# Second MLP matrix one step later, and new orders on TensorE, VectorE, GpSimd and ScalarE, in four spectral-attention layers

## The chip, the cores and the metric

One Trainium2 chip, one core. The time is the device time of one execution in microseconds. TensorE does the matmuls and transposes, ScalarE activations, VectorE and GpSimd elementwise work, SyncE issues DMAs. The engines run side by side and wait for each other on semaphores.

## The reference

The input is 4096 tokens of 256 channels. Four layers run over them, then a tail (top-1 expert layer, gated Toeplitz block, mixture MLP), which the change leaves alone. One layer, cut to what matters:

```python
h = layernorm(x, ln1)
q, k, v = split(h @ aw + ab)                       # 16 heads of 16
qk = hamilton(quat(q), quat(k)); p = hamilton(qk, quat(v))
# quat(x) = [x, difference along tokens, roll along heads, cos x]
a = ifft(fft(p) * filter).real[..., 0] * modulation # kernel: head transform, factors, back
x = x + a @ pw + pb
h = layernorm(x, ln2)
x = x + gelu(h @ fw + fb) @ mw + mb                # 256 -> 1024 -> 256
```

## The kernel before

The layers are in `attention`. The tokens are cut into NC = 8 chunks of 512, and the four layers make NG = 32 pieces of work g = layer x 8 + chunk. One loop over steps n = -3 to 35 (`STEPS`) stands in the program of every engine. In a step several pieces are in flight at different stages, and the order of the stages within a step is written out by hand for each engine; an engine works strictly in its own order.

What a step n does, by stage:
- `qkv(n, i)`, i = 0 to 5 (L341): the projections of piece n (two for each of q, k, v), each four matmul records of 128x512 into one of two PSUM banks, C[i % 2]. ScalarE evacuates each in `evac(n, i)` (L466, L467, L470), VectorE takes the fraction in `frac(n, i)` (L671) out of the same bank, and only then projection i + 2 may write it.
- the quaternion product of piece n - 1: 22 numbered operations on VectorE (`op`, L745) in two double banks `acc` and `tot`, fed by GpSimd with `tp`, `tm` (L577) and ten products `tu` in three buffers. GpSimd also takes the differences `dif` (L646) of piece n. Operation 1 reads tm and tp, both in SBUF; operations 10 and 16 also have both inputs in SBUF. Operation 21 writes tm and 22 reads it; the next step's `tm` product waits for 22.
- `r(n - 2)` (L357), the head transform into the banks D[0], D[1], `filtered` on VectorE (L694), `back(n - 2)` (L365 bias, L377) and two residual adds (`add`, L686).
- for piece n - 3 the first MLP matrix: transposes `t2` (L292), split in two parts by ScalarE (L509) and VectorE (`low2`, L679), `fc(n, f)` for f = 0 to 7 (L399 to L401) in the banks C, `gelu(f)` (L529), and the second MLP matrix `mp(n, b)`, b = 0, 1 (L365 bias, L418, 64 matmul records of 128x256) into D[b], with two more residual adds.
- `t1(n + 1)`, the transposes for the next step's projections.
- LayerNorm statistics on VectorE (`stats`, L657, L661) for kind 0 (input), 1 (first norm) and 2 (second norm); GpSimd turns them into scale and offset in `rstd` (L568 to L574), ScalarE applies them (L481).

Once a layer (n = 3, 11, 19, 27) the first MLP matrix is split into two parts: TensorE's `fold` (L325) puts the LayerNorm offset through the matrix into acc, VectorE's `split_fc` reads it (L700) and makes `fc_lo` (L703), ScalarE makes `fc_hi` (L498). Operation 1 comes behind this on VectorE in such a step.

TensorE's order in a step is: projections 0, 1; fold; t2; projections 2, 3; r; projections 4, 5; back; fc 0 to 3; t1; fc 4 to 7; mp 0, 1. Below, step means one n, and a plain step one without the fold. SyncE issues the loads of the weights, the filter and the rolled copies `rol` of q, k, v (L231 to L233), in its own order.

Of the kernel before, what the change touches and what calls it, by code (L numbers as in the profile page):

```python
# [15 lines left out]
L = 4  # L16
# [64 lines left out]
def attention(nc, d, x, ident, pair, bank, order, filled):  # L81

    with ExitStack() as ctx:
# [203 lines left out]
        def _(pe):  # L287
# [116 lines left out]
            def mp(n, b):  # L404
                g = n - 3
# [3 lines left out]
                if on(n + 1):  # L409
                    after(pe, s["t1_act"], 2 * (n + 1) + 1 + b)  # L410
                else:
                    after(pe, s["res1"], 2 * min(n - 2, NG - 1) + 1 + b)
                    after(pe, s["lo2"], 2 * g + 1 + b)
# [10 lines left out]
            for n in STEPS:  # L424
                if on(n):
                    qkv(n, 0)
                    qkv(n, 1)
                if on(n - 3) and n % NC == 3:
                    fold(n)
                if on(n - 3):  # L430
                    t2(n - 3)
                if on(n):
                    qkv(n, 2)
                    qkv(n, 3)
                if on(n - 2):
                    r(n - 2)
                if on(n):
                    qkv(n, 4)
                    qkv(n, 5)
                if on(n - 2):  # L440
                    back(n - 2)
                if on(n - 3):
                    for f in range(FC // 2):
                        fc(n, f)
# [4 lines left out]
                if on(n - 3):  # L449
                    for f in range(FC // 2, FC):  # L450
                        fc(n, f)
                    mp(n, 0)
                    mp(n, 1)

        @block.scalar
        def _(act):
# [35 lines left out]
            for n in STEPS:  # L492
                if on(n - 3) and n % NC == 3:
# [6 lines left out]
                if on(n):  # L500
                    evac(n, 0)
                    evac(n, 1)
# [7 lines left out]
                if on(n):  # L510
                    for i in range(2, 6):
                        evac(n, i)
# [43 lines left out]
        def _(pool):  # L556
# [40 lines left out]

            for n in STEPS:
                if 0 <= n + 3 < NC:
                    rstd(n + 3, 0)  # L600
                if on(n - 1):
                    g = n - 1
                    slot = g % 2
                    b, c = views(g)
                    pool.wait_ge(s["carry"], g + 1)
                    after(pool, s["ham_step"], OPS * (g - 1) + 4)
                    times(tp[:, :, :], ring[:, 1, :, slot, :], ring[:, 2, :, slot, :]).then_inc(s["tp_pool"], 1)
# [15 lines left out]
                if on(n - 2):  # L623
                    rstd(n - 2, 2)
                if 1 <= n + 1 < L:
                    l = n + 1
                    pool.wait_ge(s["later_in"], 32 * l)
                    after(pool, s["turned_out"], 16 * (l - 1))
                    for k in range(EH):
                        for j in range(3):  # L630
# [985 lines left out]
```

## Time and profile before

| | us |
|---|---|
| median of 3 runs | 2769.37 (2767.53 to 2771.38) |
| profiled execution | 2771.24, span 2769.5 |
| TensorE busy | 2365.1 (85%) |
| VectorE busy | 1683.4 (61%) |
| GpSimd busy | 1404.3 (51%) |
| ScalarE busy | 1170.7 (42%) |
| last matmul of the layers begins | 1812.70, 7.07 long |

The first 1820 us of the span are the layers, the rest the tail. The profile says what each engine did when (a timeline, in which neighbouring instructions of one kind are merged), how long it stood idle ahead of an instruction, and which engine released it. Busy times of TensorE are modelled: the next group can begin before the row's duration is over, so distances between starts are what adds up.

### The profile page before, as it was taken

The page shows a single profiled execution, that of the slowest core. Times are in us where ns is not written, and L with a number is a line of the kernel's source. Part 1 is how long each engine was busy: PE and PEld are TensorE (multiplying, and loading weights), DVE is VectorE, ACT ScalarE, POOL GpSimd, SP SyncE. Part 2 cuts the span into 40 slices and gives each one's busy share as a digit, 9 for nine tenths or more (in the row PEclk, how much of TensorE's full clock was granted, in tenths as well). Part 3 has the DMA queues.
Part 4 walks back from the last instruction along what each step waited for, and adds up shares of the span by engine and source line. Part 5 has one row for each costly group of instructions (what it writes and reads, how often), then busy time and mean ns, then how long its engine had stood idle before and what let it go on. Part 6 is the DMA issues. An engine that isn't in the chain of part 4 may idle for free. (4 is left out here: it accounts for less than half of the span.)

```text
span 2769.5 us, 29472 instructions
## 1 busy us (share of the span) xinstructions
PE 2365.1 (85%) x9260; PEld 1688.8 (61%) x9261; DVE 1683.4 (61%) x2667; ACT 1170.7 (42%) x2005; POOL 1404.3 (51%) x1023
## 2 busy tenths in 40 slices
PE   4568989989989998998998998868998997199997
PEld 3245656656656666656665665767776776066665
DVE  3787787777777777777778778353776442122222
ACT  4455565555555555555555553221001331033332
POOL 2866766765776765775766776150222221511111
PEclk9779999999999999999999999966999997599999
DMA  5211211221211221111121111040001000631110
GB/s 168 65 50 39 69 44 53 69 69 46 69 39 58 69 69 46 54 53 50 54 61 38 38 46 38 0 119 0 1 1 61 1 1 31 226 110 47 49 44 26
DMA packets 106414, 150.42 MB, mean 54 GB/s; under 512 B 30076, under 2 KB 64048, under 8 KB 105520
## 3 DMA queue, kind: packets, MB, share of 16 engines
q1 hardware_dynamic: 99632, 127.80, 15.4%
q0 software_dynamic: 6656, 21.05, 2.1%
q8 instruction: 66, 1.08, 0.2%
q14 instruction: 60, 0.49, 0.1%
HBM read 83.46 MB, written 26.62 MB: 40 GB/s over the span
## 5 line engine op out<-in xcount | busy, mean ns | idle before, releaser
L745 DVE TENSOR_TENSOR double<-double,tu 128x1024 f32<-128x1024 f32 x320 | 393.4, 1229 | 212.1 <-POOL tu L577 197.9
L341 PE MATMUL bank<-xt,at_w 128*128 128x512 f32 x768 | 385.7, 635 | 78.8 <-DVE cosv L671 72.6
L418 PE MATMUL bank<-mp_w,hid 128*128 128x256 f32 x2048 | 452.4, 379 | 0.0
L418 PEld LDWEIGHTS bank<-mp_w,hid 128*128 128x128 f32 x2048 | 388.9, 190 | 53.5
L466 ACT ACTIVATE cosv<-bank,bt 128x512 f32<-128x512 f32 x192 | 131.2, 683 | 472.6 <-PE bank L341 451.9
L341 PEld LDWEIGHTS bank<-xt,at_w 128*128 128x128 f32 x768 | 142.9, 199 | 284.1 <-DVE cosv L671 157.6
L568 POOL TENSOR_SCALAR var_eps<-mv 128x4 f32<-128x4 f32 x72 | 17.2, 239 | 486.7 <-DVE mv L661 484.0
L529 ACT ACTIVATE hid<-bank,fcb 128x512 f32<-128x512 f32 x256 | 176.3, 690 | 146.6 <-PE bank L401 145.5
L399 PE MATMUL bank<-xt_hi,fc_hi 128*128 128x512 f32 x512 | 215.8, 421 | 18.8 <-DVE cosv L671 16.1
L401 PE MATMUL bank<-xt_hi,fc_lo 128*128 128x512 f32 x512 | 201.1, 393 | 0.0
L400 PE MATMUL bank<-xt_lo,fc_hi 128*128 128x512 f32 x512 | 200.9, 392 | 0.0
L1348 POOL DMA_INDIRECT out<-rows,toki x40 | 39.0, 975 | 284.2 <-DVE rows L1565 268.6
L1258 POOL TENSOR_SCALAR ve<-mv 128x4 f32<-128x4 f32 x24 | 9.8, 408 | 339.2 <-DVE mv L1366 339.1
L686 DVE TENSOR_TENSOR x<-x,bank 128x512 f32<-128x512 f32 x128 | 84.6, 682 | 158.7 <-PE bank L418 155.1
L671 DVE SCALAR_TENSOR_TENSOR cosv<-bank,cosv 128x512 f32<-128x512 f32 x192 | 130.9, 682 | 66.1 <-ACT bank L470 66.0
L1553 DVE COPY hid<-double 128x512 f32<-128x512 f32 x80 | 51.5, 686 | 179.9 <-PE double L1141 179.9
L1155 PE MATMUL bank<-arena,hid 128*128 x640 | 149.8, 388 | 2.5 <-ACT hid L1236 2.5
L1141 PE MATMUL double<-arena,hid 128*128 x320 | 147.1, 603 | 1.7 <-ACT hid L1228 1.2
L365 PE MATMUL bank<-brow,sel 128*128 128x512 f32 x128 | 70.0, 547 | 78.4 <-DVE ham L694 53.5
L470 ACT ACTIVATE bank<-cosv,magic 128x512 f32<-128x512 f32 x192 | 132.9, 692 | 6.2
L399 PEld LDWEIGHTS bank<-xt_hi,fc_hi 128*128 128x128 f32 x512 | 96.5, 189 | 59.7 <-DVE cosv L671 28.6
L481 ACT ACTIVATE xn<-x,nb,rs 128x256 f32<-128x256 f32 x256 | 132.1, 587 | 1.1 <-POOL nb L574 1.1
(223 smaller groups left out, 5234.8 us busy)
## 6 DMA issues: line engine op xcount, KB each, us to landing
rol<-ring SPq DMA_DIRECT2D x96, 448.0 KB, 3.4
filt<-c_filter SPq DMA_DIRECT2D x32, 512.0 KB, 4.0
order<-c_fill SPq DMA_DIRECT2D x40, 258.0 KB, 3.1
arena<-L_ffn_W SPq DMA_DIRECT2D x8, 1024.0 KB, 6.2
arena<-L_ffn_W POOLq DMA_DIRECT2D x8, 1024.0 KB, 7.7
rol<-ring SPq DMA_DIRECT2D x192, 32.0 KB, 3.0
rows<-order SPq DMA_DIRECT2D x40, 130.0 KB, 2.1
rows<-order SPq DMA_DIRECT2D x40, 128.0 KB, 2.2
```

The source lines that it names most:

```text
L341: mm = pe.matmul(C[i % 2], at_w[:, k, j, P * e:P * e + P], xt1[:, k, :], start=(k == 0), stop=(k == EH - 1))
L399: pe.matmul(C[f % 2], hi, xt2_hi[:, k, :], start=(k == 0), stop=False)
L400: pe.matmul(C[f % 2], hi, xt2_lo[:, k, :], start=False, stop=False)
L401: mm = pe.matmul(C[f % 2], lo, xt2_hi[:, k, :], start=False, stop=(k == EH - 1))
L418: mm = pe.matmul(D[b][:, t * E:(t + 1) * E], hid[:, f, at:at + P], mp_w[:, f, :], start=False, stop=(t == 1 and f == FC - 1))
L466: A(to, C[i % 2], ACT.Identity, scale=TURN, bias=bt[:, l, i:i + 1])
L470: A(C[i % 2], to, ACT.Identity, bias=magic[:, 0:1]).then_inc(s["w_act"], 1)
L481: ins = A(to(t), xc[:, g % NC, t, :], ACT.Identity, scale=rs[i][:, t:t + 1], bias=nb[i][:, t:t + 1])
L529: A(hid[:, f, :], C[f % 2], ACT.Gelu, bias=fcb[:, f:f + 1]).then_inc(s["gelu"], 1)
L745: V.tensor_tensor(o, i0, i1, f).then_inc(s["ham_step"], 1)
L1141: mm = pe.matmul(bank[1 + q][:, :], xn_t[:, k, :], w1[:, bass.ds(e, 1), k, 512 * q:512 * q + 512].rearrange("p x f -> p (x f)"), start=(k ...
L1155: mm = pe.matmul(bank[5][:, 0:E], h_t[:, f, :], w2[:, bass.ds(e_down, 1), f, :].rearrange("p x n -> p (x n)"), start=(f == 0), stop=(f == ...
```

## The change

mp is moved one step later: mp(n) now works on piece n - 4 and stands between projections 1 and 2. TensorE's order in a step becomes: projections 0, 1; mp 0, 1; projections 2, 3; fold; t2; projections 4, 5; r; fc 0, 1; back; fc 2, 3; t1; fc 4 to 7. ScalarE puts evacuations 0 to 3 ahead of the second norm's split, and the making of fc_hi behind evacuation 1. On VectorE operations 1 to 4 come first (behind the fold and split in the steps that have them, with 5 to 8), then the fractions 0 and 1 and the MLP's residual adds between later operations, fraction 2 behind operation 11, low2 behind fraction 3, filtered behind fraction 5; the statistics of kind 1 move from the step's begin to its end from n = 5 on. On GpSimd tp is made at the end of the step before, the turning of later weights comes ahead of tm, and both small chains `rstd` go behind all products. SyncE's text stays. The diff, cut in places and moved left by eight columns:

```diff
...
     def mp(n, b):
-        g = n - 3
+        g = n - 4
         if b == 0:
             after(pe, s["gelu"], FC * (g + 1))
             after(pe, s["mp_in"], 16 * (g // NC + 1))
-        if on(n + 1):
-            after(pe, s["t1_act"], 2 * (n + 1) + 1 + b)
+        if on(n):
+            after(pe, s["t1_act"], 2 * n + 1 + b)
         else:
-            after(pe, s["res1"], 2 * min(n - 2, NG - 1) + 1 + b)
+            after(pe, s["res1"], 2 * min(n - 3, NG - 1) + 1 + b)
             after(pe, s["lo2"], 2 * g + 1 + b)
         bias(b, g, 1)
         for t in range(2):
...
         if on(n):
             qkv(n, 0)
             qkv(n, 1)
+        if on(n - 4):
+            mp(n, 0)
+            mp(n, 1)
+        if on(n):
+            qkv(n, 2)
+            qkv(n, 3)
         if on(n - 3) and n % NC == 3:
...
         if on(n):
-            qkv(n, 2)
-            qkv(n, 3)
-        if on(n - 2):
-            r(n - 2)
-        if on(n):
             qkv(n, 4)
             qkv(n, 5)
         if on(n - 2):
+            r(n - 2)
+        if on(n - 3):
+            fc(n, 0)
+            fc(n, 1)
+        if on(n - 2):
             back(n - 2)
         if on(n - 3):
-            for f in range(FC // 2):
-                fc(n, f)
+            fc(n, 2)
+            fc(n, 3)
         if on(n + 1):
             t1(n + 1)
         if n == 0:
...
         if on(n - 3):
             for f in range(FC // 2, FC):
                 fc(n, f)
-            mp(n, 0)
-            mp(n, 1)
 @block.scalar
 def _(act):
...
     for n in STEPS:
+        if on(n):
+            evac(n, 0)
+            evac(n, 1)
         if on(n - 3) and n % NC == 3:
             l = n // NC
             act.wait_ge(s["fc_in"], 64 * (l + 1))
...
         if on(n):
-            evac(n, 0)
-            evac(n, 1)
+            evac(n, 2)
+            evac(n, 3)
         if n == 3:
             act.wait_ge(s["turned_out"], 16 * (L - 1))
         if on(n - 3):
...
                 after(act, s["fc_pe"], FC * (n - 3))
                 A(xt2_hi[:, e, :], D[e], ACT.Copy).then_inc(s["t2_act"], 1)
         if on(n):
-            for i in range(2, 6):
-                evac(n, i)
+            evac(n, 4)
+            evac(n, 5)
             carry(n)
         if 0 <= n + 3 < NC:
             act.wait_ge(s["rs0_pool"], n + 4)
...
             pool.wait_ge(s["ham_step"], OPS * (k // 10) + used[k % 10])
         times(tu[(10 * g + u) % 3][:, :, :], p, q).then_inc(s["tu_pool"], 1)
+    def first_product(g):
+        slot = g % 2
+        pool.wait_ge(s["carry"], g + 1)
+        after(pool, s["ham_step"], OPS * (g - 1) + 4)
+        times(tp[:, :, :], ring[:, 1, :, slot, :], ring[:, 2, :, slot, :]).then_inc(s["tp_pool"], 1)
+
     for n in STEPS:
         if 0 <= n + 3 < NC:
             rstd(n + 3, 0)
+        if 1 <= n + 1 < L:
+            l = n + 1
+            pool.wait_ge(s["later_in"], 32 * l)
+            after(pool, s["turned_out"], 16 * (l - 1))
+            for k in range(EH):
+                for j in range(3):
+                    ins = V.tensor_copy(turned_here[:, k, j].rearrange("p (a h d) -> p a h d", a=4, d=HD),
+                                        later_w[k].rearrange("p a (h j d) -> p j a h d", j=3, d=HD)[:, j])
+            ins.then_inc(s["later_pool"], 1)
         if on(n - 1):
             g = n - 1
-            slot = g % 2
             b, c = views(g)
-            pool.wait_ge(s["carry"], g + 1)
-            after(pool, s["ham_step"], OPS * (g - 1) + 4)
-            times(tp[:, :, :], ring[:, 1, :, slot, :], ring[:, 2, :, slot, :]).then_inc(s["tp_pool"], 1)
             pool.wait_ge(s["dif_pool"], 2 * (g + 1))
             after(pool, s["ham_step"], OPS * g)
             if g == 0:
...
             product(g, 3, b[3], c[3])
             product(g, 4, b[2], c[0])
             product(g, 5, b[3], c[1])
-        if on(n - 2):
-            rstd(n - 2, 2)
-        if 1 <= n + 1 < L:
-            l = n + 1
-            pool.wait_ge(s["later_in"], 32 * l)
-            after(pool, s["turned_out"], 16 * (l - 1))
...
-            ins.then_inc(s["later_pool"], 1)
-        if on(n - 1):
             product(g, 6, b[1], c[3])
             product(g, 7, b[1], c[2])
-        if on(n + 2):
-            rstd(n + 2, 1)
-        if on(n - 1):
             product(g, 8, b[2], c[1])
             product(g, 9, b[3], c[0])
         if on(n):
...
                 after(pool, s["tu_pool"], 10 * (n - 1) + 7 + j)
                 V.tensor_tensor(dif[:, j - 1, :, :], a_view(j, n % 2), before_view(j, n % 2),
                                 ALU.subtract).then_inc(s["dif_pool"], 1)
+            first_product(n)
+        if on(n - 2):
+            rstd(n - 2, 2)
+        if on(n + 2):
+            rstd(n + 2, 1)
 @block.vector
 def _(dve):
...
         mul, plus, minus = ALU.mult, ALU.add, ALU.subtract
-        add(n - 4, 1, "mp_pe", "res2")
+        splits = on(n - 3) and n % NC == 3
         if 0 <= n + 3 < NC:
             dve.wait_ge(x_got[n + 3], 16)
             stats(n + 3, 0)
-        if on(n + 2):
             after(dve, s["n0_act"], min(n + 3, NC))
-            stats(n + 2, 1)
-        frac(n, 0)
-        splits = on(n - 3) and n % NC == 3
-
-        def first_op():
+            stats(n + 2, 1) if on(n + 2) else None
+
+        def begin():
             if on(g):
                 dve.wait_ge(s["tm_pool"], g + 1)
             op(1, acc, tm[:, :, :], tp[:, :, 0:CW], minus)
+            op(2, acc, acc, None, plus, 0)
+            op(3, acc, acc, None, minus, 1)
+            op(4, tot, acc, tp[:, :, 1:CW + 1], plus)
         if not splits:
-            first_op()
+            begin()
+        frac(n, 0)
+        add(n - 4, 0, "mp_pe", "res2")
+        if not splits:
+            op(5, acc, acc, None, plus, 2)
         frac(n, 1)
+        if not splits:
+            op(6, tot, tot, qs, mul)
+            op(7, acc, acc, tm[:, :, :], plus)
+            op(8, acc, acc, None, plus, 3)
+        add(n - 4, 1, "mp_pe", "res2")
         if splits:
             split_fc(n // NC)
             dve.wait_ge(s["fold_dve"], n // NC + 1)
-            first_op()
-        low2(n - 3, 0)
-        low2(n - 3, 1)
-        op(2, acc, acc, None, plus, 0)
-        op(3, acc, acc, None, minus, 1)
-        op(4, tot, acc, tp[:, :, 1:CW + 1], plus)
-        frac(n, 2)
-        op(5, acc, acc, None, plus, 2)
-        op(6, tot, tot, qs, mul)
-        frac(n, 3)
-        op(7, acc, acc, tm[:, :, :], plus)
-        op(8, acc, acc, None, plus, 3)
-        filtered(n - 2)
+            begin()
+            op(5, acc, acc, None, plus, 2)
+            op(6, tot, tot, qs, mul)
+            op(7, acc, acc, tm[:, :, :], plus)
+            op(8, acc, acc, None, plus, 3)
         op(9, tm[:, :, :], acc, q0, mul)
...
         op(10, acc, k0, v2, mul)
+        op(11, tot, tot, tm[:, :, :], minus)
+        frac(n, 2)
+        op(12, acc, acc, None, plus, 4)
+        frac(n, 3)
+        low2(n - 3, 0)
+        low2(n - 3, 1)
+        op(13, acc, acc, None, plus, 5)
         frac(n, 4)
-        op(11, tot, tot, tm[:, :, :], minus)
-        op(12, acc, acc, None, plus, 4)
+        op(14, acc, acc, None, minus, 6)
         frac(n, 5)
-        op(13, acc, acc, None, plus, 5)
-        add(n - 2, 0, "back_pe", "res1")
-        add(n - 2, 1, "back_pe", "res1")
-        if on(n - 2):
-            stats(n - 2, 2)
-        op(14, acc, acc, None, minus, 6)
+        filtered(n - 2)
         if on(g):
...
         op(18, acc, acc, None, plus, 7)
+        add(n - 2, 0, "back_pe", "res1")
+        add(n - 2, 1, "back_pe", "res1")
+        if on(n - 2):
+            stats(n - 2, 2)
         op(19, acc, acc, None, minus, 8)
         op(20, acc, acc, None, plus, 9)
         if on(g):
...
         if on(g):
             after(dve, s["back_pe"], 2 * g)
         op(22, ham[:, :, :], tot, tm[:, :, :], minus)
-        add(n - 3, 0, "mp_pe", "res2")
+        if on(n + 2) and n + 3 >= NC:
+            after(dve, s["n0_act"], NC)
+            stats(n + 2, 1)
         if n == -1:
...
```

## Rows read from the trace of the kernel before

**Rows 1.** Windows: us; busy PE, PEld, DVE, ACT, POOL; PE clock, DMA share, GB/s.
```profile
812.20:863.50 51.30, 46.74 (x181) 32.15 (x180) 38.89 (x52) 29.08 (x44) 36.50 (x23) 1.00 0.22 67
```

**Rows 2.** Timeline of TensorE, one plain step: start, us, work, idle before, releaser.
```profile
849.13 0.50 PE L365 MATMUL bank<-brow,sel 128*128 128x512 f32 x1 [0.78 <-ACT hid L529]
...
856.62 7.07 PE L418 MATMUL bank<-mp_w,hid 128*128 128x256 f32 x32
863.53 3.60 PE L341 MATMUL bank<-xt,at_w 128*128 128x512 f32 x8
866.96 1.04 PE L292 MATMUL bank<-ident,xn 128*128 128x128 f32 x8
868.27 1.98 PE L341 MATMUL bank<-xt,at_w 128*128 128x512 f32 x4 [0.28 <-DVE cosv L671]
...
872.24 3.60 PE L357 MATMUL bank<-ham,heads 128*128 128x512 f32 x8
...
878.94 1.98 PE L341 MATMUL bank<-xt,at_w 128*128 128x512 f32 x4 [1.01 <-DVE cosv L671]
882.60 0.50 PE L365 MATMUL bank<-brow,sel 128*128 128x512 f32 x1 [1.68 <-DVE ham L694]
...
888.73 0.50 PE L399 MATMUL bank<-xt_hi,fc_hi 128*128 128x512 f32 x1 [0.56 <-DVE cosv L671]
...
900.52 0.50 PE L365 MATMUL bank<-brow,sel 128*128 128x512 f32 x1 [0.78 <-ACT hid L529]
```

**Rows 3.** Timeline of VectorE, the same step.
```profile
871.48 2.55 DVE L745 TENSOR_TENSOR double<-double,tu 128x1024 f32<-128x1024 f32 x2
...
889.72 1.27 DVE L686 TENSOR_TENSOR x<-x,bank 128x512 f32<-128x512 f32 x2
891.09 1.41 DVE L657 BATCH_NORM_STATS2 stat<-x 128x6 f32<-128x256 f32 x4
...
897.32 1.23 DVE L745 TENSOR_TENSOR double<-double,tu 128x1024 f32<-128x1024 f32 x1 [4.37 <-POOL tu L577]
```

**Rows 4.** Timeline of GpSimd, the same step.
```profile
893.04 0.23 POOL L568 TENSOR_SCALAR var_eps<-mv 128x4 f32<-128x4 f32 x1 [13.45 <-DVE mv L661]
...
894.89 2.40 POOL L577 TENSOR_TENSOR tu<-dif,cosv 128x1024 f32<-128x1024 f32 x1
```

**Rows 5.** Timeline of GpSimd, step 4: tm and the second product behind it.
```profile
239.72 2.35 POOL L577 TENSOR_TENSOR tm<-dif 128x1024 f32<-128x1024 f32 x1
...
244.32 3.34 POOL L577 TENSOR_TENSOR tu<-cosv,rol 128x1024 f32<-128x1024 f32 x1
```

**Rows 6.** Timeline of VectorE, step 4: operation 1.
```profile
242.10 3.35 DVE L745 TENSOR_TENSOR double<-tm,tp 128x1024 f32<-128x1024 f32 x1 [4.12 <-POOL tm L577]
```

**Rows 7.** Timeline of TensorE, four places behind a pause.
```profile
246.10 3.78 PE L341 MATMUL bank<-xt,at_w 128*128 128x512 f32 x4 [6.08 <-DVE cosv L671]
...
1752.68 3.67 PE L357 MATMUL bank<-ham,heads 128*128 128x512 f32 x8 [1.67 <-DVE xt_lo L679]
...
2135.20 1.04 PE L1019 MATMUL double<-ident,rows 128*128 128x128 f32 x8
2138.91 8.86 PE L1081 MATMUL bank<-arena,hid 128*128 128x256 f32 x32 [2.68 <-DVE hid L1449]
```

**Rows 8.** Windows behind the first of these pauses, columns as in rows 1.
```profile
246.00:250.00 4.00, 3.90 (x5) 1.83 (x6) 3.86 (x6) 0.08 (x1) 4.00 (x3) 0.50 0.00 0
250.00:254.00 4.00, 4.00 (x8) 1.50 (x8) 3.96 (x5) 1.88 (x3) 4.00 (x2) 0.72 0.01 2
```

**Rows 9.** Timeline of TensorE, begins of step 11 and step 12.
```profile
598.93 3.60 PE L341 MATMUL bank<-xt,at_w 128*128 128x512 f32 x8
...
658.11 3.60 PE L341 MATMUL bank<-xt,at_w 128*128 128x512 f32 x8
```

**Rows 10.** Groups by line, 300 to 1700 us: the fold of three steps (busy, mean ns).
```profile
L325 PE MATMUL double<-ln,fc_whole 128*128 128x1 f32 x96 | 14.7, 287 | 2.7 <-DMA ln<-L_attn_ln_b 2.7
```

**Rows 11.** Timeline of VectorE, step 11: fc_lo.
```profile
610.00 2.48 DVE L703 SCALAR_TENSOR_TENSOR fc_lo<-fc_whole,ln,fc_hi 128x1024 fp32r<-128x1024 f32 x2
```

More of the change, by code:

```diff
@@ L622, in _ @@
                     product(g, 5, b[3], c[1])
-                if on(n - 2):
-                    rstd(n - 2, 2)
-                if 1 <= n + 1 < L:
-                    l = n + 1
-                    pool.wait_ge(s["later_in"], 32 * l)
-                    after(pool, s["turned_out"], 16 * (l - 1))
-                    for k in range(EH):
-                        for j in range(3):
-                            ins = V.tensor_copy(turned_here[:, k, j].rearrange("p (a h d) -> p a h d", a=4, d=HD),
-                                                later_w[k].rearrange("p a (h j d) -> p j a h d", j=3, d=HD)[:, j])
-                    ins.then_inc(s["later_pool"], 1)
-                if on(n - 1):
                     product(g, 6, b[1], c[3])
                     product(g, 7, b[1], c[2])
-                if on(n + 2):
-                    rstd(n + 2, 1)
-                if on(n - 1):
                     product(g, 8, b[2], c[1])
```

## The prediction

> **What bounds the kernel now.** I first read the page's busy times and the windows table. TensorE is busy 46.7 of the 51.3 us of one step of the layers, VectorE 38.9, GpSimd 36.5, ScalarE 29.1 [rows 1]. Then TensorE's timeline of one step, for what stands between its groups. The step repeats every 51.39 us (the first bias matmul of the second MLP matrix at 849.13 and again at 900.52). In it TensorE waits 1.01 us for projection 5, 1.68 for the filtered product, 0.56 in the first MLP matrix and 0.78 ahead of the second [rows 2]. Each restart also costs a pipeline fill that the idle column does not count. Laid end to end from their starts the groups are: second matrix 14.40 (849.13 to 863.53), six projections at 1.71 each (3.43 for two), transposes 0.85 and 0.8, head transform 3.4, projection back 3.9, first matrix 11.3. The sum is 44.9 us, so 6.4 of 51.4 us are holes, nearly all of them a bank that goes through ScalarE and VectorE before TensorE gets it back. I call 45.1 TensorE's floor, with 0.2 for one more change between matmul kinds.
>
> VectorE's timeline shows where its slack is: it runs without a break through its middle, with 1.25 to 1.3 us from one 128x1024 operation to the next (2.55 for two) and 0.6 per half-width one (1.27 for two), and waits 4.37 us for GpSimd's late product [rows 3]. GpSimd's timeline shows why: that product stands behind a small chain of 1.85 us (893.04 to 894.89) that waited for VectorE's statistics [rows 4].
>
> **What the change does to TensorE's order.** The second matrix (14.4 us) goes between projections 1 and 2, so the evacuation of those banks is hidden: a bank comes back 4.74 us after its projection started (863.53 to 868.27 [rows 2]), far less than 14.4. The first two groups of the first matrix go between head transform and projection back, which hides the 1.68 us filter wait. The third projection pair has only its predecessors and the transposes between. If nobody else were late, the holes would shrink to about 0.7 us and the step to 45.8. So the question is what is late next.
>
> **The chain that is late next.** In the changed order VectorE ends its step with operation 22 and, from step 5 on, the statistics of the next chunk (1.9 us, from 891.09 until GpSimd takes them at 893.04 [rows 3, 4]). GpSimd waits for these, does the small chain (1.9), and only then the product tm, which writes a buffer that operation 22 reads. VectorE's first operation waits for tm, and its first four operations now stand ahead of every bank hand-over. I walk this ring from the start of tm, T = 0:
> - operation 1 starts at 2.4. The trace has this case: tm starts at 239.72, operation 1 at 242.10 and then takes 3.35 us, not the 1.28 of its neighbours [rows 3, 5, 6]; it is so each time it starts with tm's end, in three early steps of three. GpSimd's product that starts with it runs its 2.3, and GpSimd's next takes 3.34. Two operations with both inputs in SBUF do not run beside each other. So operation 1 ends at 5.7, the product for operation 3 at 7.9, operation 3 starts at 8.0, 4 at 9.25.
> - fraction 0 at 10.4, residual add at 11.0 (0.6 each), 5 at 11.6, fraction 1 at 12.8, 6 to 8 to 17.1, add, 9 at 17.7. Operation 10 starts at 19.0 with both inputs in SBUF, again beside a product of GpSimd that ends at 19.6: it ends at 20.7 (unhindered 20.3). 11 at 20.8, fraction 2 at 21.9.
> - TensorE gets the bank at T + 22.7 and starts projection 4, then 5, then the head transform (3.60 to its end [rows 2]), ready at 29.7. VectorE, after operations 12 to 14 and the other fractions, would reach the filter at 29.2, so it waits 0.5.
> - 15 at 30.9, 16 at 32.2. It too reads SBUF twice, and GpSimd is by then in its two differences; no row has this pair. It costs nothing (no clash) to 1.0 (half of one difference); I take 0.9, since the nearest row, that of the first operation, shows a clash. 17, 18, two adds, statistics, 19 to 22: operation 22 ends at 45.2, statistics at 47.2, small chain at 49.1 = next T.
>
> So this ring alone gives 49.1 us a step (48.1 to 49.1), 2.3 below now, not the 5.6 that TensorE's holes promise.
>
> **What 49.1 does to TensorE's clock.** TensorE has 45.1 us of work in it, so 4 us of idle, and all of them in one place: ahead of projection 4, directly behind the 0.85 us of transposes. It then does no other matmul for nearly 5 us. Rows on what follows a pause: after 6.08 us a projection takes 3.78 instead of 1.98, with a granted clock of 0.50 and 0.72 in the two following 4 us windows [rows 7, 8]. In the later stage, transposes at 2135.20 and then a pause up to 2138.91, 3.7 us behind the last other matmul, give 8.86 us for 32 matmuls that take 7.07 elsewhere [rows 2, 7]; so it is three times of three (2138.91 and two like it). Against: a head transform 3.7 us behind the last other matmul, at 1752.68, took 3.67, full speed [rows 7]. So rows of 3.7 us fall on both sides, and mine is longer than both. The loss is 1.8 us (3.78 less 1.98, 8.86 less 7.07) to 3.1 (half of 4 us and 0.28 of the next 4), and it lies on the ring, since head transform and filter hang on projections 4 and 5. With 2.4, the middle, more 0.2 for the later second difference, a step is 51.7 (50.9 to 52.4). The pause stays: 51.7 less 45.1 less 2.4 is 4.2 us.
>
> The Trainium skill ("TensorE: Matmul & The Clock Gate", Part 4: PE-mode transpose) says that a transpose does not count as a busy TensorE in the way a matmul does. The row at 2135.20 agrees. By that rule the transposes lengthen the pause; were they counted as work, the pause would be 4 us and the case closer to the edge.
>
> **Steps that split the first matrix (n = 11, 19, 27, and n = 3).** They are 59.18 us now (598.93 to 658.11 [rows 9]). The fold of the LayerNorm bias (96 matmuls in three steps, 14.7 us, so 4.9 each [rows 10]) moves behind the second matrix and projection 3. That starts 21.2 us after the step's begin and ends near 26. VectorE needs the fold before operation 1, and fc_lo (2.48 [rows 11]) before it too; then eleven operations in a row, 1.25 to 1.3 each and one clash, until fraction 2 at 43.7 and projection 4 at 44.4. In a plain step of 49.1 projection 4 starts at 26.1 (22.1 of work ahead of it and the 4 us of pause). So a split step is 49.1 + 18.3 + 2.4 = 69.8, about 70, 10.7 longer than now.
>
> **Edits costed at nothing.** ScalarE's reordering: it is idle 22 of 51 us [rows 1], and the second matrix covers the first evacuations; with no such cover they would hold up projection 2 by the 4.74 us above, less the projections between. The turning of later weights on GpSimd goes ahead of tm in steps 1 and 2 (2 us each), where the moved tp gives 2.3 back. SyncE's text is unchanged; its load of the second matrix now waits 18 us into step 8l+3, and what is queued behind it (filter, rolled copies) is wanted 10 us later or more.
>
> **The sum,** against the profiled execution, 2771.24 us:
> - 22 plain steps: 22 x (51.7 - 51.4) = +7
> - step 4, now some 7 us longer than a plain one by its 6.08 us wait [rows 7]: -7
> - steps 5 and 31, without the statistics ahead of tm: 45.8 - 51.4, twice: -11
> - three split steps: +32
> - start (step 3 carries the fold too, and its fraction 2 comes some 17 us later; its second matrix, 14.4 us, moves into step 4): +3
> - end: the second matrix of the last chunk becomes a step of its own, 14.4 + 0.9, and the missing statistics and filled wait give back 5: +10
> Together +34: 2805. The profiled execution is 1.9 us above the median of the runs, so 2803.
>
> **Rivals.** (a) **The clock holds through the pause**: steps at 49.1 us. Then 22 x -2.3, -9 for step 4, -11, +32, +3, +10 = -26, 2744. For it: 1752.68. Against it: the three pauses of this kind in the later stage [rows 7]. (b) **The ring is shorter** because the SBUF clashes do not happen where I put them and TensorE keeps its clock: 47 us, the pause 2 us. 22 x -4.4, -11, -11, +24, +3, +10 = -82, 2688. Against it: rows 5 and 6. (c) **Half of the steps fall cold**, as rows on both sides of it exist for a shorter pause: about +4, 2773. My forecast is itself the slower side: one mechanism, TensorE's restart at half clock behind a pause ahead of projection 4; it decides once the ring exceeds about 49 us. At its upper loss of 3.1 the time is 2820. That the change does not do what it says (holes stay) is not likely for the wait at the filter, but is in effect (c).
>
> **How the numbers follow.** Forecast 0.60, (a) 0.22, (b) 0.10, (c) 0.08. The forecast is slower, (a) and (b) faster, (c) neither; 0.2% (5.5 us) is about what a measurement of this kernel can tell from no change. Faster 0.32, same 0.08, slower 0.60. The range leaves out (b) and the top of the forecast: 2736 to 2826. The forecast's own range is 2785 to 2826.
>
> **What would show it.** Right: TensorE idle about 4 us ahead of projection 4 on VectorE's fraction, 3.8 us for that projection and a granted clock below 1.0 in each plain step; VectorE idle about 4.3 us ahead of operation 1 on GpSimd's tm; operation 1 at 3.35; the wait at the filter and the one ahead of the second matrix gone; a hole of 17 us in steps 11, 19 and 27. Wrong: operation 1 at 1.6, a clock of 1.00 throughout, or plain steps under 48 us.

## The result and the profile after

| | us |
|---|---|
| changed kernel, median of 4 runs | 2790.8 (2786.2 to 2791.1) |
| before, beside it, median of 4 runs | 2769.95 |
| ratio | 1.0072, 95% interval 1.0055 to 1.0090 |
| span of the profiled execution, after and before | 2789.3 and 2769.5 |

The changed kernel is slower by 20.8 us. The forecast was 2803, or 34 above the run before. First TensorE's timeline of one plain step of the changed kernel. The columns are start, us, work, and idle before with its releaser. The line numbers are those of the changed kernel, where L341 are still the projections.

```profile
707.90 3.59 PE L341 MATMUL bank<-xt,at_w 128*128 128x512 f32 x8
...
718.70 7.07 PE L418 MATMUL bank<-mp_w,hid 128*128 128x256 f32 x32
725.60 3.60 PE L341 MATMUL bank<-xt,at_w 128*128 128x512 f32 x8
729.04 1.04 PE L292 MATMUL bank<-ident,xn 128*128 128x128 f32 x8
733.57 5.40 PE L341 MATMUL bank<-xt,at_w 128*128 128x512 f32 x8 [3.50 <-DVE cosv L679]
738.81 3.60 PE L357 MATMUL bank<-ham,heads 128*128 128x512 f32 x8
...
744.99 0.39 PE L365 MATMUL bank<-brow,sel 128*128 128x512 f32 x1
```

Against [rows 2], the waits of 1.01, 1.68, 0.56 and 0.78 us are gone: the groups before 729.04 and those from 738.81 on follow each other without an idle entry. One wait of 3.50 us stands in their place, ahead of projection 4, and projections 4 and 5 behind it take 5.40 us; 3.71 is what they take where TensorE keeps its clock (below).

This step (n = 13) is one of six of its kind, with a pause of 3.50 to 3.60 us. In the other 16 plain steps the pause is 3.69 or 3.70, and the transposes ahead of it wait as well, 0.17 to 1.35 us. Step 16, TensorE and VectorE:

```profile
883.87 1.06 PE L292 MATMUL bank<-ident,xn 128*128 128x128 f32 x8 [1.00 <-issue]
888.62 5.33 PE L341 MATMUL bank<-xt,at_w 128*128 128x512 f32 x8 [3.69 <-DVE cosv L679]
...
883.08 0.68 DVE L694 TENSOR_TENSOR x<-x,bank 128x512 f32<-128x512 f32 x1
```

The profile names no releaser for this wait, but `t2` waits in the program for both of the MLP's residual adds, whose bank it writes, and in all 16 steps it starts 0.10 us behind the end of the second one (883.76 here). So TensorE idles in two places, not in one. The windows around the pause of step 13 have the columns of [rows 1].

```profile
725.00:730.00 5.00, 5.00 (x20) 2.79 (x18) 4.76 (x6) 2.45 (x4) 4.82 (x3) 1.00 0.00 0
730.00:734.00 4.00, 0.50 (x2) 0.30 (x2) 3.97 (x4) 2.39 (x5) 0.57 (x1) 1.00 0.00 0
734.00:740.00 6.00, 6.00 (x11) 2.42 (x10) 5.41 (x7) 2.95 (x5) 4.69 (x2) 0.72 0.00 0
```

The granted clock is 1.00 up to the pause and through it, and 0.72 in the 6 us behind it: part of those 6 us at 1.2 GHz and the rest at 2.4. The other side of the exchange stands in VectorE's timeline of the same step:

```profile
713.29 3.42 DVE L753 TENSOR_TENSOR double<-tm,tp 128x1024 f32<-128x1024 f32 x1 [4.35 <-POOL tm L584]
...
732.84 0.68 DVE L679 SCALAR_TENSOR_TENSOR cosv<-bank,cosv 128x512 f32<-128x512 f32 x1
...
742.51 1.29 DVE L702 TENSOR_TENSOR ham<-bank,filt 128x512 f32<-128x512 f32 x2 [0.79 <-PE bank L357]
...
744.97 2.04 DVE L753 TENSOR_TENSOR double<-ring,cosv 128x1024 f32<-128x1024 f32 x1
```

and in GpSimd's:

```profile
709.03 0.23 POOL L575 TENSOR_SCALAR var_eps<-mv 128x4 f32<-128x4 f32 x1 [5.17 <-DVE mv L669]
...
710.89 2.36 POOL L584 TENSOR_TENSOR tm<-dif 128x1024 f32<-128x1024 f32 x1
713.25 2.37 POOL L584 TENSOR_TENSOR tu<-rol,cosv 128x1024 f32<-128x1024 f32 x1
715.58 3.35 POOL L584 TENSOR_TENSOR tu<-cosv,rol 128x1024 f32<-128x1024 f32 x1
```

VectorE ends its statistics, GpSimd takes them at 709.03 and does the small chain, tm starts at 710.89, and operation 1 at 713.29 lasts 3.42 us. This is the ring of the forecast, place by place. Fraction 2 (732.84) comes 21.95 us after tm's start, where the forecast had 21.9.

How often operations clash is seen in the groups by line, the view of [rows 10], here of 300 to 1600 us (busy, mean ns | idle before). After:

```profile
L753 DVE TENSOR_TENSOR double<-tm,tp 128x1024 f32<-128x1024 f32 x24 | 72.5, 3019 | 91.4 <-POOL tm L584 91.4
L753 DVE TENSOR_TENSOR double<-ring,cosv 128x1024 f32<-128x1024 f32 x25 | 54.7, 2188 | 0.9
```

and the same groups before:

```profile
L745 DVE TENSOR_TENSOR double<-tm,tp 128x1024 f32<-128x1024 f32 x24 | 38.5, 1604 | 0.0
L745 DVE TENSOR_TENSOR double<-ring,cosv 128x1024 f32<-128x1024 f32 x25 | 30.8, 1233 | 0.9
```

Operation 1 went from 1.60 to 3.02 us on average, operation 16 from 1.23 to 2.19 (1.28 to 2.97 in the plain steps, so its clash varies): each now falls beside a GpSimd operation that reads SBUF as it does. Operation 1 at 713.29 starts 0.04 us behind such a product of 2.37 and takes its own 1.23 and 2.2 more. The Trainium skill ("SBUF — State Buffer", SBUF: two separate sides) calls the access that VectorE and GpSimd share an exclusive lock, held for a whole instruction; these rows agree. A split step (n = 11) on TensorE and VectorE:

```profile
608.99 4.04 PE L325 MATMUL double<-ln,fc_whole 128*128 128x1 f32 x32
...
631.34 5.97 PE L341 MATMUL bank<-xt,at_w 128*128 128x512 f32 x8 [16.50 <-DVE cosv L679]
...
615.53 1.23 DVE L753 TENSOR_TENSOR double<-tm,tp 128x1024 f32<-128x1024 f32 x1
```

16.5 us idle, since VectorE starts operation 1 (615.53) only behind the fold and fc_lo, and ten more operations stand between it and fraction 2. From the starts of the second matrix's first bias matmul, step by step, the account against the run before is:

| part of the layers | forecast | measured |
|---|---|---|
| start up to step 4 | +3 | -0.2 |
| step 4 | -7 | -6.5 |
| step 5 | -5.6 | -3.7 |
| 22 plain steps (51.39 before; forecast 51.7; 51.23 after) | +7 | -3.5 |
| three split steps (together 177.8 before, 204.9 after) | +32 | +27.1 |
| step 31 and end of the layers | +4.4 | +11.9 |
| tail | 0 | -5.5 |
| sum of the spans | +34 | +19.6 |

The tail, whose text is the same, runs from the last matmul of the second matrix (1819.4 and 1844.7) to the span's end in 950.1 us before and 944.6 after. In the eleven kernels below it lasts 943 to 951 us, so the last line but one is scatter.

### The profile page after: what moved, and what is told of

The parts are those of the page before. It is cut to its first block and busy times, and to the rows that moved or that the text cites. A ratio compares the mean times of both kernels' runs of the same rounds, so it can differ in the third digit from the quotient of the medians.

```text
span 2789.3 us, 29472 instructions
## 1 busy us (share of the span) xinstructions
PE 2350.7 (84%) x9260; PEld 1708.9 (61%) x9261; DVE 1758.0 (63%) x2667; ACT 1164.1 (42%) x2005; POOL 1401.6 (50%) x1023
## 3 DMA queue, kind: packets, MB, share of 16 engines
q8 instruction: 66, 1.08, 0.2%
## 5 line engine op out<-in xcount | busy, mean ns | idle before, releaser
L341 PE MATMUL bank<-xt,at_w 128*128 128x512 f32 x768 | 418.0, 695 | 207.2 <-DVE cosv L679 204.4
L341 PEld LDWEIGHTS bank<-xt,at_w 128*128 128x128 f32 x768 | 167.4, 224 | 405.9 <-DVE cosv L679 225.5
L399 PE MATMUL bank<-xt_hi,fc_hi 128*128 128x512 f32 x512 | 222.0, 434 | 1.6 <-DVE xt_lo L687 1.6
L753 DVE TENSOR_TENSOR double<-tm,tp 128x1024 f32<-128x1024 f32 x32 | 90.8, 2839 | 114.6 <-POOL tm L584 114.6
L584 POOL TENSOR_TENSOR tu<-dif,rol 128x1024 f32<-128x1024 f32 x32 | 75.3, 2354 | 132.9 <-DVE double L753 132.9
L649 POOL TENSOR_TENSOR dif<-ring 128x1024 f32<-128x1024 f32 x64 | 129.9, 2052 | 15.2 <-ACT ring L481 15.2
```

What stands on the lines that cost most here:

```text
L341: mm = pe.matmul(C[i % 2], at_w[:, k, j, P * e:P * e + P], xt1[:, k, :], start=(k == 0), stop=(k == EH - 1))
L399: pe.matmul(C[f % 2], hi, xt2_hi[:, k, :], start=(k == 0), stop=False)
L753: V.tensor_tensor(o, i0, i1, f).then_inc(s["ham_step"], 1)
```

## The experiments

All are edits of the changed kernel unless said otherwise. "Held" means that projections 4 and 5 took 3.71 us for eight matmuls, not 5.2 or more. Means of plain steps are over the same 22 steps.

**Small chain behind product 3** (from step 6 on; the reading that tm hangs on it):

```diff
                     product(g, 3, b[3], c[3])
+                    if on(n + 1) and n + 2 >= NC:
+                        rstd(n + 1, 1)
...
-                if on(n + 2):
+                if on(n + 2) and n + 3 < NC:
                     rstd(n + 2, 1)
```

> The changed kernel, but from step 6 on GpSimd's small chain for the first norm stands behind its fourth product of the next step, and no longer between VectorE's last statistics and tm. Nothing is removed. Theory (ring of VectorE and GpSimd sets the step, and its length makes the pause that costs TensorE its clock): tm starts right behind operation 22, the statistics run beside it, so the ring loses 3.8 us, from 49.1 to 45.3. TensorE's pause shrinks to under 1.5 us, its clock holds, and a plain step is 46 to 47 instead of 51.2, a split step 62 to 64: 25 x -4.5 and 3 x -6 = -130 against 2790, so 2660 (2640 to 2690). Rival (TensorE's own order or its clock is the bound whatever the ring does): no more than 10 us either way.

Measured 2726.5 us, 0.9856 [0.9839, 0.9872] of before, 64 below the changed kernel; plain steps 48.08: 46.9 us in the 11 in which the clock held, 48.6 to 48.9 in nine, 51.5 and 51.8 in two. The wait for tm went as forecast, but the step did not fall to 46 or 47 on average, and the time is 37 us above the range. GpSimd:

```profile
930.36 2.36 POOL L584 TENSOR_TENSOR tm<-dif 128x1024 f32<-128x1024 f32 x1 [3.27 <-DVE ham L755]
935.91 2.36 POOL L584 TENSOR_TENSOR tu<-rol,cosv 128x1024 f32<-128x1024 f32 x1 [3.19 <-ACT cosv L560]
```

ScalarE, behind the last gelu:

```profile
931.35 2.07 ACT L485 ACTIVATE xn<-x,nb,rs 128x256 f32<-128x256 f32 x4
933.43 1.28 ACT L560 ACT_TABLE_LOAD   x1
934.72 2.95 ACT L560 ACTIVATE cosv<-cosv 128x1024 f32<-128x1024 f32 x3
```

VectorE:

```profile
932.75 1.23 DVE L755 TENSOR_TENSOR double<-tm,tp 128x1024 f32<-128x1024 f32 x1 [0.58 <-POOL tm L584]
938.31 1.23 DVE L755 TENSOR_TENSOR double<-double,tu 128x1024 f32<-128x1024 f32 x1 [4.32 <-POOL tu L584]
```

Operation 1 is back at 1.23 us, as no product starts beside it, but operation 2 waits 4.32 for product 0, which waits for the first cosine: the next ring runs over ScalarE, and is 46.9 us long. The theory was right on the cause and blind to what is late next.

**Projection 3 twice**, to shorten the pause and leave all else:

```diff
-                for k in range(EH):
+                for k in [*range(EH)] * (2 if i == 3 else 1):
                     mm = pe.matmul(C[i % 2], at_w[:, k, j, P * e:P * e + P], xt1[:, k, :],
```

> The changed kernel with the matmuls of projection 3 done twice into the same bank: 1.7 us more work a step for TensorE, ahead of its pause. Same result. Theory (the clock falls in the pause and the fall lengthens the ring): the pause without matmuls falls from 4.5 us to 2.8, the clock holds at 2.4 GHz, projection 4 and 5 take 3.7 instead of 5.4 to 6, and a plain step is 49.1 to 49.4 instead of 51.2, in spite of more work: 25 x -2 = -50, so about 2740 (2730 to 2755). Rival 1 (clock without effect on the step, which hangs on the ring alone): 2790, since the work fits in the pause. Rival 2 (TensorE is the bound): 1.7 x 32 = +54, 2845.

Measured 2782.5 us, 1.0051 [1.0034, 1.0068]. That is outside the range expected, and 8 us below the changed kernel where 50 were expected. The pause fell only to 1.8 to 3.5 us, and the clock held in about a third of the steps. Those took 48.5 to 49.1 us, the others 50.6 to 51.7. The filler was too small for a verdict on the time; the steps that held already show the ring's 49.

**Projection 3 three times**, the same with a larger filler (3 in place of 2):

> The changed kernel with projection 3's matmuls done three times (the output is the same, the work is 3.4 us of TensorE more per step). It fills the 3.5 to 3.7 us pause ahead of projection 4 to some 0.2 to 0.6 us. Theory (the pause lets the clock fall, and the slow projections 4 and 5 lengthen the ring of 49.1 us): projections 4 and 5 take 3.7 us in nearly all steps, plain steps 49.0 to 49.6 us, 25 x 2.1 us less than 2790.8 us and a little back in the last steps: 2740 us, 2728 to 2755. Rival 1: the pause isn't the cause of the slow projections, they stay near 5.4 us and the time at 2785 to 2800 us. Rival 2: the doubled work itself pushes bank and fraction 3 back, then the steps are over 52 us and the time over 2800 us.

Measured 2748.0 us, 0.9913 [0.9897, 0.9930]. TensorE:

```profile
910.51 7.03 PE L341 MATMUL bank<-xt,at_w 128*128 128x512 f32 x16
917.38 1.04 PE L292 MATMUL bank<-ident,xn 128*128 128x128 f32 x8
918.98 3.71 PE L341 MATMUL bank<-xt,at_w 128*128 128x512 f32 x8 [0.56 <-DVE cosv L679]
```

and VectorE, where the wait for tm is what it was:

```profile
898.76 3.37 DVE L753 TENSOR_TENSOR double<-tm,tp 128x1024 f32<-128x1024 f32 x1 [4.35 <-POOL tm L584]
```

With 3.4 us more matmul work per step the kernel is 43 us faster. The clock held in every plain step, and they last 48.5 to 49.3 us, mean 48.95. This is the ring alone, forecast at 49.1. The fallen clock therefore costs 51.23 - 48.95 = 2.3 us a step, forecast 2.4 and 0.2. Projections 4 and 5 take 5.61 us on average in the changed kernel and 3.71 here, which is 1.9 of it; operation 16 takes 2.29 there and 1.85 here, which is the remaining 0.4. The likely reason is that GpSimd's differences, made behind the evacuation of the last projection, then meet it later; no run tests that.

**The fold between the two halves of the second matrix**, with the second residual add behind it on VectorE:

```diff
                     mp(n, 0)
+                if on(n - 3) and n % NC == 3:
+                    fold(n)
...
                     mp(n, 1)
...
-                if on(n - 3) and n % NC == 3:
-                    fold(n)
...
```

> The changed kernel with the fold put between the two halves of the second MLP matrix in the four steps that have it, and VectorE's residual add of the second half behind its operation 5 there. Theory (a split step is long since VectorE's eleven operations start only behind the fold, 21 us into the step): the fold ends at 15 instead of 26, split steps shorten by 9 to 11 us each, from 68.5 to about 58.5, three times -10 and something in step 3: -30, about 2760 (2752 to 2770). Rival (fc_hi, the load or the extra half-clock after the hole holds these steps as long): within 6 us of 2790.

Measured 2761.5 us, 0.9973 [0.9963, 0.9982]; split steps 58.8, 58.2 and 60.5 us, the plain ones 51.2 as before this edit. TensorE in the split step:

```profile
597.52 4.00 PE L325 MATMUL double<-ln,fc_whole 128*128 128x1 f32 x32
...
621.63 5.11 PE L341 MATMUL bank<-xt,at_w 128*128 128x512 f32 x8 [5.59 <-DVE cosv L680]
```

The 16.5 us hole is 5.6. The place of the fold alone is worth 29 us and turns the change from a loss into a gain of 0.3%.

**One more power in the small chain**, 1.1 us (the output is the same):

```diff
                 pool.wait_ge(s["small"], smalls[0])
+                if i == 1 and g >= NC - 1:
+                    small(V.tensor_tensor(rs[i][:, :], ve[i][:, :], half[:, :], ALU.pow))
+                    pool.wait_ge(s["small"], smalls[0])
```

> The changed kernel with one more small operation of 1.1 us (the power done twice) in GpSimd's small chain between VectorE's last statistics and tm, in the steps from 5 on. Theory (ring): each plain step grows by 1.1 us, 51.2 to 52.3, in all about 24 to 27 times 1.1 = +28, 2819 (2812 to 2828). Rival (GpSimd has slack here, the step hangs on TensorE): no change, 2790.

Measured 2800.5 us, 1.0117 [1.0097, 1.0137]: +10, not +28. VectorE:

```profile
717.14 3.37 DVE L756 TENSOR_TENSOR double<-tm,tp 128x1024 f32<-128x1024 f32 x1 [5.44 <-POOL tm L587]
...
748.70 1.41 DVE L756 TENSOR_TENSOR double<-ring,cosv 128x1024 f32<-128x1024 f32 x1
```

The wait for tm is longer by the full 1.09 us, but the plain steps only by 0.5 (51.73). Operation 16 takes 1.70 us on average over the plain steps, in place of 2.29, as it now meets less of GpSimd's differences, and the filter is waited for 0.67 us, not 0.76; the two cover the rest. The expectation, which passed the delay on one for one, missed by this.

**Late small chain and moved fold together**:

> Both orders at once: GpSimd's small chain behind product 3 (alone 2726.5 us) and the fold between the two halves of the second MLP matrix (alone 2761.5 us, 29.3 us below the changed kernel). If the two work at different places (plain steps there, three split steps here) they add up: 2726.5 - 29.3 = 2697 us, 2688 to 2706, with split steps of 58 to 61 us. Rival: in the split steps of the first run another engine than the fold's waiters ends last, so less than half of the 29 us is left: above 2710 us.

Measured 2695.4 us, 0.9734 [0.9717, 0.9750]; plain steps 48.10, split steps 60.5, 58.5, 58.4. They add up.

**The cosines ahead of the third normalisation**, on top of that:

```diff
+                if on(n):
+                    slot = n % 2
+                    for j in (2, 1, 0):
+                        after(act, s["f_dve"], 6 * n + 2 * j + 2)
+                        A(cosv[:, slot, j, :, :], cosv[:, slot, j, :, :], ACT.Sin, scale=-TWO_PI).then_inc(s["cos_act"], 1)
                 if on(n - 2):
...
                     norm(n - 2, 2, lambda t: xn[:, t, :], "n2_act")
-                if on(n):
...
```

> The run before it in this batch, and on ScalarE the three cosines ahead of the third normalisation (2.06 us, table load 1.28 us behind it). With the small chain gone from the ring, GpSimd's product 0 waited 3.19 us for the first cosine, and the ring measured 46.9 us. Theory: the cosine comes 2.06 us earlier, product 0 with it, the ring falls to 44.9 us and TensorE's own 45.1 us bounds the plain steps; fraction 2 comes 2.06 us earlier too, so that the 2.02 us pause ahead of projection 4 is nearly closed and projections 4 and 5 take 3.7 us in nearly all steps. Plain steps 45.1 to 46.5 us, taken 45.8 against a mean near 47.9: 25 steps x 2.1 = 53 us less, 2645 us, 2625 to 2665. Rival: the normalisation, 4.2 us later, or VectorE's order ends last instead, and the time stays within 15 us of the run without this edit.

Measured 2683.5 us, 0.9695 [0.9661, 0.9729]; plain steps 47.80, and 47.2 where the clock held, in about two of three. That is the profiled execution, 2676.7 us; the four lie between 2675.2 and 2694.5. So the gain is 12 us instead of 50, and a step with the clock held is not shorter than in the version before it (46.9); it only holds in 15 of 22 steps, there in 10. TensorE:

```profile
933.05 1.04 PE L292 MATMUL bank<-ident,xn 128*128 128x128 f32 x8
936.39 3.71 PE L341 MATMUL bank<-xt,at_w 128*128 128x512 f32 x8 [2.30 <-DVE cosv L682]
```

and VectorE:

```profile
929.82 0.69 DVE L697 TENSOR_TENSOR x<-x,bank 128x512 f32<-128x512 f32 x1 [0.64 <-PE bank L418]
930.42 1.22 DVE L756 TENSOR_TENSOR tm<-double,ring 128x1024 f32<-128x1024 f32 x1
931.74 2.74 DVE L756 TENSOR_TENSOR double<-ring,rol 128x1024 f32<-128x1024 f32 x1
...
935.65 0.68 DVE L682 SCALAR_TENSOR_TENSOR cosv<-bank,cosv 128x512 f32<-128x512 f32 x1
```

The add waits for TensorE's own last matmul of the second matrix, and operations 9, 10 (stretched) and 11 stand between it and fraction 2. The pause thus moves along with TensorE's work: 44.9 + 2.3 = 47.2 us a step, however early the products are.

**The cosines alone**, that edit without the other two:

> The changed kernel with the three cosines ahead of the third normalisation on ScalarE, and nothing else. Theory: there the ring runs over the small chain and the product tm on GpSimd, and product 0 started behind tm without a wait, so the earlier cosine frees nothing: 2791 us, 2784 to 2798, op 1 still waits near 4.35 us for tm. Rival: the cosine ended the ring here as well, and the time falls by 25 steps x 1 to 2 us, to 2740 to 2765 us.

Measured 2780.0 us, 11 below the changed kernel and 4 below the range expected. Operation 1 still waits 4.34 us for tm; the plain steps are 50.95, 0.3 shorter. Two steps alone make that: in steps 9 and 28 the clock held behind a pause of 3.43 or 3.44 us, and they took 48.3 and 48.4 us; the other 20 average 51.2. Most of the rest comes from where the statistics are not ahead of tm: step 5 fell from 47.4 to 45.7, step 31 from 44.5 to 42.7, the two behind it by 1.5 and 3.1. There the cosine ended the ring, and for these steps the rival was right.

**Fraction 2 ahead of operation 11**, on the version with all three edits:

```diff
-                op(11, tot, tot, tm[:, :, :], minus)
                 frac(n, 2)
+                op(11, tot, tot, tm[:, :, :], minus)
```

> The version with the late small chain, the moved fold and the early cosines (2683.5 us), and on VectorE fraction 2 ahead of op 11 instead of behind it. In that version projection 4 still waits 2.30 us for fraction 2, which stands behind op 9, a stretched op 10 and op 11, all of them behind the add that waits for the last matmul of the second MLP matrix; TensorE's 45.1 us and that pause make the 47.2 us of its steps. Theory: fraction 2 comes one op (1.14 us) earlier, the pause falls to 1.2 us, the clock holds in all steps and they last 45.1 + 1.2 = 46.2 us against a mean of 47.8: 24 x 1.6 = 38 us less, 2645 us, 2630 to 2662. Rival: the ring of VectorE and GpSimd is as long as 47 us here, and the time stays within 10 us.

Measured 2664.0 us, 0.9616 [0.9597, 0.9635], the fastest of all. TensorE:

```profile
928.44 1.98 PE L341 MATMUL bank<-xt,at_w 128*128 128x512 f32 x4 [1.04 <-DVE cosv L682]
931.50 1.99 PE L341 MATMUL bank<-xt,at_w 128*128 128x512 f32 x4 [1.08 <-DVE cosv L682]
```

Projection 4's pause fell as expected and the clock held in all plain steps, but projection 5 now waits 1.08 us for fraction 3, which still stands behind operations 11 and 12. Two waits of together 2.1 us give 47.3, not 46.2; in the plain steps the gain is the clock's alone. The three split steps give 5 us more (57.2 to 57.9 in place of 58.8 to 60.3).

**Fraction 2 ahead of operation 10**, likewise:

```diff
                 op(9, tm[:, :, :], acc, q0, mul)
+                frac(n, 2)
...
                 op(11, tot, tot, tm[:, :, :], minus)
-                frac(n, 2)
```

> As the run before it, with fraction 2 two ops earlier, ahead of op 10. Its bank is ready only 1.9 us after op 9's end, so VectorE stands still for 1.9 us with op 10 queued behind; projection 4 starts right behind the transposes (pause 0.2 us). TensorE alone would give 45.3 us, VectorE's and GpSimd's ring, 45 us or somewhat less there, grows by 1.9 us to 46 to 47 us: 2650 us, 2638 to 2672, so no better than the run before it. Rival: VectorE's ring has over 2 us of slack, then 45.3 us a step and 2623 us.

Measured 2670.9 us, 0.9640 [0.9621, 0.9658]; plain steps 47.7 to 47.8. VectorE stands still 1.92 us ahead of fraction 2, and TensorE waits 0.22 and then 2.35 us:

```profile
881.17 1.98 PE L341 MATMUL bank<-xt,at_w 128*128 128x512 f32 x4 [0.22 <-DVE cosv L682]
885.51 1.98 PE L341 MATMUL bank<-xt,at_w 128*128 128x512 f32 x4 [2.35 <-DVE cosv L682]
```

The wait only moved from one projection to the next.

**Fraction 2 ahead of operation 11 in the changed kernel alone**:

> The changed kernel with fraction 2 ahead of op 11 on VectorE, nothing else. The pause ahead of projection 4 falls from 3.69 to 2.55 us, as in the run with projection 3 twice (2782.5 us), but here projections 4 and 5 also start 1.14 us earlier. Theory (the slow projections cost the ring only by how much later their banks and the filter's input come): where the clock holds a step lasts 49.1 us, where it falls 49.1 + (2.2 - 1.1) = 50.2 us, mean 49.8 against 51.3: 25 x 1.5 = 38 us less, 2752 us, 2740 to 2768. Rival: only whether the clock holds counts, then the time is that of projection 3 twice, 2778 to 2786 us.

Measured 2746.6 us (2746.0 to 2758.8), 0.9921 [0.9905, 0.9937]. The time is the forecast one, its working only in part. In the profiled execution, the slowest of the five, plain steps average 50.24: 48.5 to 49.0 in the five where the clock held, 49.3 to 49.9 in six and 50.8 to 52.3 in eleven where it fell, not 50.2:

```profile
871.41 5.20 PE L341 MATMUL bank<-xt,at_w 128*128 128x512 f32 x8 [2.43 <-DVE cosv L679]
...
920.43 1.98 PE L341 MATMUL bank<-xt,at_w 128*128 128x512 f32 x4 [2.43 <-DVE cosv L679]
923.49 1.98 PE L341 MATMUL bank<-xt,at_w 128*128 128x512 f32 x4 [1.08 <-DVE cosv L679]
```

The second step has both projections at full speed, again with a wait between them, 5.05 us in all. In the first the slow clock costs only 0.15 us more, since it fills that wait. In other steps the eight took up to 6.78 us, more than in the changed kernel, which used up the 1.14 us gained; why the clock stayed low longer there is open. When it fell goes with the wait ahead of the transposes: it held in five of the six steps in which that was at most 0.10 us, and in none of the 16 with 0.12 to 1.02 us, at nearly the same pause (2.27 to 2.44 us). That is read from one trace; no run changes this wait alone.

## Why the prediction was right, and where it was off

- **Holes of TensorE filled**: as forecast. The waits at the filter and ahead of the second matrix are gone; the one large wait is that of projection 4.
- **All idle time in one place, 4.2 us**: right in sum, wrong in place. Over the 22 plain steps the pause ahead of projection 4 is 3.65 us on average, and the other 0.57 stands ahead of the transposes, for VectorE's second residual add. The forecast walked that add (it stands ahead of operation 9) but not what TensorE does with its bank.
- **Ring of VectorE and GpSimd, 49.1 us**: 48.95 with the clock held, by projection 3 three times. Its cause, statistics and small chain ahead of tm, was shown by the late small chain (-64 us). Each clash was where the forecast put it: operation 1 at 3.42 us, operation 10 at 1.71 (1.7), operation 16 at 1.85 with the clock held (+0.6, taken 0.9) and at 1.28 to 2.97 with it fallen.
- **Fallen clock, 2.4 us and 0.2 for a difference**: 2.3. Rival (a), the clock holds, is the run with the larger filler, 2748 us against the 2744 worked out for it. So this mechanism decides the sign, with the split steps: with either of them gone the time is below before's. Projection 4 took the forecast 3.8 us in eight of the 22 steps and 2.4 to 3.6 in the others, where the clock fell only after it had begun. That the row at 2135.20 agrees with a transpose not counting as work, as the forecast says, is half of the evidence: the pause ahead of 1752.68 also has 1.06 us of transposes in it, and there the clock held. Two later runs lean the forecast's way. With the cosines ahead of the normalisation a wait of 2.30 us or little more behind the transposes lost the clock in 7 of 22 steps; with fraction 2 ahead of operation 10 one of 2.35 us directly behind projection 4 lost it in none. That is in line with what the Trainium skill ("TensorE: Matmul & The Clock Gate", Part 4: PE-mode transpose) says of transposes. But these runs differ in more than that, and none put other matmuls in the transposes' place, so it is not shown.
- **Plain steps 51.7**: 51.23, half a microsecond less in 22 steps, 10 of the 14 us by which the sum of the spans was forecast too high. Six of the 22 were 50.1 or 50.2, those in which the transposes did not wait and the pause was 3.50 to 3.60; the other 16 took 51.4 to 51.9. The forecast had one length for all.
- **Split steps about 70**: 68.3 on average. The fold of step 11 ended 25.0 us after the step's begin (587.85 to 612.9), forecast near 26, and projection 4 began at 43.5, forecast 44.4: the term was 1.5 us too large in each, 5 in all. The mechanism was shown by the moved fold.
- **Start +3**: nothing; step 4 begins at 232.44, in the run before at 232.63. What hid the late fraction 2 of step 3 was not traced.
- **Steps 5 and 31 at 45.8**: 47.4 and 44.5, together right, one by one not. In step 5 the first cosine ended the ring, a path that the forecast did not walk; with the cosines early it is 45.7. The same omission made the expectation of the late small chain 66 us too low.
- **End +10 with step 31's -5.6**: 7.5 us too little. The last steps, in which VectorE still waits for a bank but TensorE has little to do, were summed and not walked. Shares of it were not measured one by one.
- With the tail's 5.5 us of scatter these misses of both signs make the 14 us in the spans, 12 in the medians.

## What to carry to other kernels

To fill one engine's holes, walk the ring of every other engine through the new order before counting the gain: here 5.6 us of filled holes a step became 0.2. VectorE's statistics and four small instructions of GpSimd stood ahead of the product that opens the next step, which with the two engines' clashes made a ring of 49.0 us, and the pause this left on TensorE cost 2.3 us of clock. A hand-over of a bank that sits behind several large operations of VectorE sets a pause on TensorE that moves with it; the cheap cure is to issue the fraction earlier, until the next bank's hand-over is late. And once one wait is removed, name the next at once: in four of the eleven runs the gain was cut by a wait one place further on (the cosine, the add, fraction 3 twice).

## What was not expected of the hardware

- **The same pause goes both ways.** In the run with both orders at once, the wait ahead of projection 4 is 2.02 us in nearly all plain steps, and the projections behind it take 3.71 and 5.40 us, mostly in turn:

```profile
803.00 3.71 PE L341 MATMUL bank<-xt,at_w 128*128 128x512 f32 x8 [2.02 <-DVE cosv L682]
849.93 5.40 PE L341 MATMUL bank<-xt,at_w 128*128 128x512 f32 x8 [2.02 <-DVE cosv L682]
898.58 3.71 PE L341 MATMUL bank<-xt,at_w 128*128 128x512 f32 x8 [2.02 <-DVE cosv L682]
```

  With 2.30 us (cosines ahead of the normalisation) it held in about two of three steps, with 0.2 to 0.9 in all plain ones, with 3.43 and 3.44 in both steps that had it (the cosines alone), and with 3.5 to 3.7 in none of the changed kernel's. So between 2 and 3.7 us a pause has no one price in these runs, and what decides it is open. The Trainium skill ("TensorE: Matmul & The Clock Gate", Part 1: The HAM clock gate) says that the chip judges the engine's activity in a window that runs freely and does not start anew with the kernel; the changing outcome of one and the same pause fits, but no run here tests it.
- **Split in two it cost no clock.** Waits of 1.04 and 1.08 us with a projection between them, and of 0.22 us behind the transposes and 2.35 between the two projections, left the clock up in every plain step.
- **More work, less time.** Doing one projection two more times, with the same result each time, made the kernel 43 us faster, as it kept the clock up through a pause that was there anyway.
